# Moving small work between engines in a pipelined four-block attention and feed-forward kernel

### What is the reference?

```python
x = x + xattn0(layernorm(x), ctx, Wq, bq, Wk, bk, Wv, bv, Wo, bo)   # 8 heads of 8 channels, T = 256 positions
x = x + bit_ffn(layernorm(x), gate_w, gate_b, val_w, val_b, out_w, out_b)
x = x + xattn1(layernorm(x), ctx, mask)                              # masked softmax(x ctx^T / 16) ctx
x = x + ternary_ffn(x, w_gate_up, w_proj)                            # silu(gate) * up, RMS norm, projection

# xattn0: q, k, v are projections over the 64 channels; rotary, then softmax(q k^T / sqrt(8)) v
_apply_rotary: t * cos(pos) + concat([-t[half:], t[:half]]) * sin(pos)
# bit_linear: x is rounded to 8-bit steps with a scale per row, w to -1, 0, 1 times mean|w|
gamma_x = clip(max|x|, 1e-5); x_dq = round(x * 127 / gamma_x) * gamma_x / 127
```

### What does the change do?

Both projections are evicted by ScalarE with their bias (`pn`, `pc`), and GpSimd does both products with the tables (`r1`, `r2`). The first layer norm's application `xnP` goes from ScalarE to GpSimd. Small scale products of the quantisation go from VectorE to two GpSimd steps (`gs`, `os`), and a few products are folded into scales of weights. The context's transpose for the second attention is loaded from memory (`cT`, laid out by the host) and no longer made on TensorE. The 16 columns of maxima of both key halves are transposed at once. The lists of all engines are new in their order.

```diff
-                    for k in range(NK):
-                        m = nc.tensor.transpose(bank[0:NH, 128 * k:128 * k + 128], mx[:, p % 2, k, :], ident)
+                    m = nc.tensor.transpose(bank[0:NH * NK, 0:128], flat(mx[:, p % 2, :, :]), ident)
...
-                    for c in range(2 * NK):
-                        m = nc.tensor.transpose(bank[:, 128 * c:128 * c + 128],
-                                                (xnD, cB)[c // NK][:, 128 * (c % NK):128 * (c % NK) + 128], ident)
+                    for c in range(NK):
+                        m = nc.tensor.transpose(bank[:, 128 * c:128 * c + 128], xnD[:, 128 * c:128 * c + 128], ident)
...
+                elif name == "cT":
+                    after_apart(sp, "sc", p - 2)
+                    sp.dma_start(cT[:, p % 2, :, :], ctx_t[p]).then_inc(S[("cT_even", "cT_odd")[p % 2]], 16)
...
-                elif kind == "pc":
-                    after(act, "proj", p, 1)
-                    after(act, "r2", p - 1)
+                elif kind in ("pn", "pc"):
+                    by, dst, i = {"pn": ("r1", pn, 0), "pc": ("r2", pc, 1)}[kind]
+                    after(act, "proj", p, i)
+                    after(act, by, p - 1)
                     for f in range(2):
-                        m = nc.scalar.activation(pc[:, T * f:T * f + T], psW[:, BANK["proj1"], T * f:T * f + T],
-                                                 ACT.Identity, bias=qkb[:, 2 * f + 1:2 * f + 2])
+                        m = nc.scalar.activation(dst[:, T * f:T * f + T], psW[:, BANK[f"proj{i}"], T * f:T * f + T],
+                                                 ACT.Identity, bias=qkb[:, 2 * f + i:2 * f + i + 1])
...
-                elif kind == "xnP":
-                    after(act, "rsP", p)
-                    after(act, "proj", p - 1, 1)
-                    m = nc.scalar.activation(xnP[:], xP[:], ACT.Identity, scale=rsP[:, 1:2], bias=nmP[:])
...
-                elif kind in ("xnB", "xnD", "xnC"):
+                elif kind in ("xnP", "xnB", "xnD", "xnC"):
                     dst, src, nm, rs, ready, last_use = {
+                        "xnP": (xnP, xP, nmP, rsP, "rsP", "proj"),
...
                     m = nc.gpsimd.tensor_scalar(dst[:], src[:], nm[:], rs[:, 1:2], ALU.add, ALU.mult)
...
+                elif kind == "gs":
+                    sc = sB[:, p % 2, :]
...
+                    nc.gpsimd.tensor_scalar(sc[:, 4:5], sc[:, 1:2], gam_q[:, 0:1], 1.0, ALU.mult, ALU.mult)
+                    nc.gpsimd.tensor_scalar(sc[:, 7:8], sc[:, 1:2], sc[:, 1:2], gam_q[:, 2:3], ALU.mult, ALU.mult)
+                    m = nc.gpsimd.tensor_scalar(sc[:, 5:6], sc[:, 2:3], sc[:, 2:3], gam_q[:, 1:2], ALU.mult, ALU.mult)
+                elif kind == "os":
...
+                    m = nc.gpsimd.tensor_scalar(sc[:, 9:10], sc[:, 6:7], sc[:, 7:8], 1.0, ALU.mult, ALU.mult)
...
-                elif kind == "r2":
+                elif kind in ("r1", "r2"):
...
-                    m = nc.gpsimd.tensor_tensor(r2[:], pc[:].rearrange("p (a t) -> p a t", a=2),
-                                                sinT.unsqueeze(1).broadcast_to([P, 2, T]), ALU.mult)
+                    m = nc.gpsimd.tensor_tensor(dst[:], {"pn": pn, "pc": pc}[src][:].rearrange("p (a t) -> p a t", a=2),
+                                                by.unsqueeze(1).broadcast_to([P, 2, T]), ALU.mult)
...
-                    nc.vector.tensor_scalar(sc[:, 4:5], sc[:, 1:2], gam_q[:, 0:1], None, ALU.mult)
-                    nc.vector.tensor_scalar(sc[:, 5:6], sc[:, 1:2], sc[:, 1:2], gam_q[:, 1:2], ALU.mult, ALU.mult)
                     m = nc.vector.reciprocal(sc[:, 2:3], sc[:, 1:2])
...
-                elif kind == "r1":
...
-                        m = nc.vector.scalar_tensor_tensor(out=r1[:, f, :], in0=psW[:, BANK["proj0"], T * f:T * f + T],
-                                                           scalar=qkb[:, 2 * f:2 * f + 1], in1=cosT,
-                                                           op0=ALU.add, op1=ALU.mult)
...
-                    inner(1, nc.vector.tensor_scalar(sc[:, 6:7], sc[:, 3:4], sc[:, 5:6], 1e-5, ALU.mult, ALU.max))
-                    inner(2, nc.vector.reciprocal(sc[:, 7:8], sc[:, 6:7]))
-                    nc.vector.tensor_scalar(sc[:, 9:10], sc[:, 6:7], gam_q[:, 2:3], None, ALU.mult)
-                    m = nc.vector.tensor_scalar(sc[:, 8:9], sc[:, 7:8], sc[:, 5:6], 127.0, ALU.mult, ALU.mult)
+                    inner(1, nc.vector.tensor_scalar(sc[:, 6:7], sc[:, 3:4], sc[:, 5:6], 1.0 / 127.0, ALU.max, ALU.mult))
+                    m = nc.vector.reciprocal(sc[:, 8:9], sc[:, 6:7])
```

More of the change, by code:

```diff
@@ L25 @@
 U8 = mybir.dt.uint8
+I32 = mybir.dt.int32
 ALU = mybir.AluOpType
@@ new lines @@
+    "dve": """cl2:-1 amB:-3 mx4:0 sxB:-3 wx:-5 mx5:0 ct0:-3 hC0:-6 bsP:3 ra0:3 ct1:-3 rc:-2 mx6:0 mx7:0 hC1:-6 mx8:0
+           mx9:0 x4:-7 x3:-5 val:2 bsC:-5 ct2:-3 mvC:-5 mx10:0 mx11:0 mvP:3 gv:2 aB0:-3 cl1:1 mx12:0 mx13:0 x2:-4
+           mx14:0 bsD:-4 hB0:-3 fx1:0 aB1:-3 fx0:1 mvD:-4 mx15:0 cl0:2 bsB:-2 hB1:-3 ra2:2 mvB:-2 ra1:3 amH:-3 fx2:-2
+           bs:2 mx0:1 mx1:1 aC0:-5 mx2:1 aC1:-5 sx:-3 mx3:1""",
+    "act": """fr0:1 c2:1 E3:-1 xq:-3 pD:-5 tc2:-3 E4:-1 hr1:-4 E5:-1 pTc:-5 ab1:2 hi:1 c0:13 tc4:-5 c1:2 hh0:-6 E6:-1
+           E7:-1 tc3:-4 pn:2 sq:-6 rn0:2 E8:-1 tB0:-3 E9:-1 tc5:-5 fr1:1 mn:1 rn2:0 u0:-1 E10:-1 tc1:-2 xh:-5 hh1:-6
+           E11:-1 tB1:-3 E12:-1 x1:-2 E13:-1 pc:2 mxc:0 md:0 E14:-1 E15:-1 tc0:0 ab2:2 th0:-5 rn1:2 th1:-5 E0:0 E1:0
+           u1:-1 fr2:0 ab0:3 E2:0 xcTc:-4 hr0:-3 vst:2 xr:-2""",
@@ L90 @@
+    "pool": """qa0:2 r1:1 xb:-3 hq0:-4 rq:-3 gs:-3 rot:1 hq1:-4 qa2:0 rs:-5 qb2:-1 hl0:-6 os:-4 lo:1 rsC:-5 qa1:2 rsP:3
+           xnC:-5 om:-2 xl:-5 ms:-6 hl1:-6 rsD:-4 qb1:1 rsB:-2 qb0:2 xnP:3 xnB:-2 xnD:-4 r2:2""",
+    "sp": """kq:1 xT:-5 st:-7 cB:-4 xA:-1 hT:-6 cT:-3 xP:4 sg:-1 ov:-1 sm:12 br:1 cP:3 d1:-1 qT:-2 ht:-3 or:-1""",
 }
@@ new lines @@
+           proj0:7 ro:0 T5:4 S7:5 S8:5 bg0:2 T6:4 Bg0:2 tn5:0 T7:4 T8:4 S9:5 S10:5 pv0:4 pv1:4 bg1:2 T9:4 S11:5 T10:4
+           S12:5 Bg1:2 y:3 S13:5 bv0:2 T11:4 S14:5 Bd:1 bv1:2 S15:5 T12:4 T13:4 Bv0:2 Bv1:2 mxp:5 S0:6 S1:6 T14:4
+           T15:4 proj1:7 Cg0:0 pv2:4 S2:6 S3:6 T0:5 T1:5 pv3:4 xcT:1 Cg1:0 sc:1 S4:6 T2:5 Cu0:0 T3:5 T4:5 S5:6 pT:1
+           Cu1:0 ro:1 S6:6 T5:5 v:7 T6:5 S7:6 pv0:5 S8:6 T7:5 bg0:3 S9:6 Bg0:3 T8:5 pv1:5 S10:6 T9:5 S11:6 T10:5
+           proj0:8 S12:6 bv0:3 bg1:3 T11:5 bv1:3 S13:6 T12:5 Bg1:3 Bv0:3 Bd:2 Bv1:3 S14:6 S15:6 T13:5 T14:5 y:4
@@ new lines @@
+    "act": """wl0:0 vst:0 wl1:0 pn:0 pc:0 wl2:0 wl3:0 mn:0 c0:0 hi:0 c1:0 pn:1 ab0:0 pc:1 c2:0 ab1:0 ab2:0 rn0:0 hi:1
+           rn1:0 pn:2 fr0:0 mxc:0 vst:1 md:0 pc:2 E0:0 E1:0 tc0:0 E2:0 E3:0 E4:0 hi:2 E5:0 vst:2 E6:0 E7:0 E8:0 E9:0
+           E10:0 fr1:0 E11:0 E12:0 pn:3 E13:0 E14:0 E15:0 mxc:1 u0:0 md:1 rn2:0 u1:0 E0:1 E1:1 pc:3 E2:1 E3:1 E4:1
+           vst:3 E5:1 hi:3 E6:1 E7:1 fr2:0 E8:1 E9:1 pn:4 tc1:0 E10:1 E11:1 E12:1 E13:1 x1:0 u0:1 mxc:2 E14:1 E15:1
+           md:2 pc:4 xr:0 u1:1 E0:2 E1:2 xq:0 tc2:0 E2:2 E3:2 E4:2 E5:2 vst:4 hi:4 E6:2 E7:2 tB0:0 E8:2 E9:2 u0:2
+           E10:2 E11:2 pn:5 tB1:0 x1:1 mxc:3 E12:2 E13:2 md:3 pc:5 E14:2 E15:2 E0:3 E1:3 xr:1 u1:2 E2:3 hr0:0 xq:1
+           E3:3 hr1:0 tc3:0 E4:3 E5:3 vst:5 E6:3 E7:3 hi:5 E8:3 pn:6 tB0:1 E9:3 u0:3 E10:3 E11:3 tB1:1 E12:3 E13:3
+           x1:2 E14:3 E15:3 mxc:4 md:4 pc:6 u1:3 hr0:1 xcTc:0 xr:2 tc4:0 E0:4 pD:0 xq:2 E1:4 E2:4 pTc:0 hr1:1 E3:4
+           E4:4 vst:6 hi:6 E5:4 E6:4 tB0:2 E7:4 pn:7 E8:4 tc5:0 E9:4 u0:4 x1:3 xh:0 E10:4 E11:4 tB1:2 E12:4 E13:4
+           mxc:5 E14:4 E15:4 md:5 th0:0 pc:7 E0:5 E1:5 u1:4 xcTc:1 xr:3 xq:3 th1:0 E2:5 pD:1 hr0:2 pTc:1 E3:5 hr1:2
+           E4:5 E5:5 vst:7 E6:5 hi:7 E7:5 hh0:0 tB0:3 E8:5 u0:5 E9:5 E10:5 pn:8 xh:1 E11:5 E12:5 tB1:3 hh1:0 E13:5
+           E14:5 x1:4 E15:5 mxc:6 sq:0 md:6 pc:8 u1:5 th0:1 th1:1 xcTc:2 E0:6 xr:4 E1:6 xq:4 vst:8 E2:6 pD:2 E3:6
+           hr0:3 pTc:2 E4:6 hi:8 E5:6 E6:6 hh0:1 hr1:3 E7:6 E8:6 pn:9 tB0:4 E9:6 u0:6 E10:6 E11:6 E12:6 hh1:1 xh:2
+           x1:5 sq:1 E13:6 tB1:4 mxc:7 E14:6 E15:6 md:7 pc:9 u1:6 E0:7 E1:7 th0:2 hr0:4 th1:2 xcTc:3 E2:7 E3:7 hr1:4
+           vst:9 pD:3 hi:9 pTc:3 hh0:2 E4:7 E5:7 xr:5 xq:5 E6:7 E7:7 hh1:2 E8:7 E9:7 u0:7 pn:10 E10:7 tB0:5 E11:7
+           E12:7 x1:6 E13:7 mxc:8 xh:3 tB1:5 pc:10 E14:7 md:8 E15:7 sq:2 u1:7 E0:8 E1:8 th0:3 th1:3 E2:8 xr:6 hr0:5
+           E3:8 xcTc:4 E4:8 vst:10 xq:6 pD:4 E5:8 hr1:5 pTc:4 hi:10 E6:8 hh0:3 E7:8 hh1:3 pn:11 E8:8 tB0:6 E9:8 u0:8
+           E10:8 sq:3 E11:8 xh:4 tB1:6 E12:8 x1:7 E13:8 pc:11 mxc:9 md:9 E14:8 E15:8 th0:4 th1:4 E0:9 E1:9 u1:8 hr0:6
+           xcTc:5 vst:11 E2:9 xr:7""",
@@ new lines @@
+    "pool": """rsP:0 xnP:0 id:0 rsP:1 r1:0 r2:0 rot:0 xnP:1 lo:0 qa0:0 r2:1 r1:1 qa1:0 rot:1 rsP:2 xnP:2 lo:1 qb0:0 qb1:0
+           rsP:3 r1:2 r2:2 xnP:3 rot:2 lo:2 qa2:0 r1:3 rsP:4 xnP:4 r2:3 rot:3 qb2:0 lo:3 om:0 rsB:0 xnB:0 r1:4 rsP:5
```

(103 more changed lines are left out.)

329 lines of the change are left out of this document (114 added, 215 removed).

### What does the profiler show before the change?

How to read it: one execution, slowest core, us unless ns; L and a number is a source line. 1 busy time by engine, 2 the same in 40 slices (tenths; PEclk the granted TensorE clock), 3 DMA queues, 4 the chain that set the end, 5 groups by cost and what they waited for, 6 DMA issues and landing times. The chain is left out here.

```text
span 813.8 us, 21881 instructions
## 1 busy us (share of the span) xinstructions
PE 755.0 (93%) x6898; PEld 396.7 (49%) x6898; DVE 737.4 (91%) x1636; ACT 688.5 (85%) x1383; POOL 556.4 (68%) x1079
## 2 busy tenths in 40 slices
PE   2688999999999999999999999999999999999886
PEld 1233344444555555555555555555555445444443
DVE  3898798999999999999999999999999999988865
ACT  3788887979899999999999989999998888887644
POOL 3765646677777777777777777777776776667531
PEclk9555898999999999999999999999999999999999
DMA  8410222254535444454454454544443535434230
GB/s 297 144 52 21 70 64 69 71 106 86 127 83 118 112 112 116 108 117 116 116 112 112 113 118 106 112 112 112 104 116 101 105 87 117 101 79 97 62 69 21
DMA packets 197950, 82.57 MB, mean 101 GB/s; under 512 B 139710, under 2 KB 196670, under 8 KB 197836
## 3 DMA queue, kind: packets, MB, share of 16 engines
q1 hardware_dynamic: 193260, 74.63, 39.6%
...
## 5 line engine op out<-in xcount | busy, mean ns | idle before, releaser
L1132 DVE TENSOR_REDUCE mx<-psS 128x2 f32<-128x512 f32 x512 | 333.7, 679 | 20.1 <-PE psS L624 18.6
L807 ACT ACTIVATE prob<-psT 128x512 f32<-128x512 f32 x512 | 291.2, 602 | 25.0 <-PE psT L632 19.1
L646 PE MATMUL psW<-prob,vst 128*32 128x256 f32 x2048 | 142.9, 400 | 0.1
L624 PE MATMUL psS<-KQ 31*128 31x256 f16 x1024 | 137.6, 285 | 4.9 <-DVE mx L1132 3.9
L632 PE MATMUL psT<-KQ 32*128 32x256 f16 x1024 | 129.1, 280 | 6.5 <-ACT prob L807 3.3
L735 PE MATMUL psW<-guT,xT 128*128 128x512 bf16 x512 | 131.9, 386 | 3.2 <-DMA xT<-stage 2.3
L646 PEld LDWEIGHTS psW<-prob,vst 128*32 128x32 f32 x2048 | 55.0, 112 | 61.3 <-issue 32.9
L1032 POOL TENSOR_TENSOR stage<-stage 128x512 f16<-128x512 f32 x60 | 69.6, 1162 | 14.7 <-ACT stage L918 14.5
L735 PEld LDWEIGHTS psW<-guT,xT 128*128 128x128 f16 x512 | 42.9, 99 | 68.0 <-issue 32.6
L624 PEld LDWEIGHTS psS<-KQ 31*128 31x128 f16 x1024 | 40.6, 93 | 60.7 <-DVE mx L1132 38.5
L698 PE MATMUL psW<-tern,xqT 128*128 128x512 bf16 x256 | 69.5, 385 | 0.0
...
## 6 DMA issues: line engine op xcount, KB each, us to landing
...
```

Of the source, the lines that this page charges most:

```text
L624: m = nc.tensor.matmul(psS[:, n % 2, T * k:T * k + T], KQ[p % DEEP][r, 1, g, 128 * k:128 * k + 128], KQ[p % DEEP][r, 0, g, :], start=True, ...
L646: m = nc.tensor.matmul(bank[32 * j:32 * j + 32, :], vst[p % DEEP][:, k, 4 * n + j, :], prob[:, (4 * n + j) % 8, k, :], start=(k == 0), sto ...
L807: m = nc.scalar.activation(flat(prob[:, n % 8, :, :]), psT[:, n % 2, :], ACT.Exp, scale=float(HC) ** -0.5)
L1132: m = nc.vector.tensor_reduce(mx[:, p % 2, :, 4 * (n % 4) + n // 4], psS[:, n % 2, :].rearrange("p (c s) -> p c s", c=NK), AX.X, ALU.max)
```

### How long did it take before?

| | before |
|---|---|
| median of 3 runs | 819.47 us (817.03 to 821.35) |
| profiled execution | 815.65 us, span 813.8 us |
| PE busy | 755.0 us, 93% |
| DVE busy | 737.4 us, 91% |
| ACT busy | 688.5 us, 85% |
| POOL busy | 556.4 us, 68% |
| DMA queue q1, share of 16 engines | 39.6% |

### Faster or slower?

Change in run time: -1.2%.

The changed kernel takes 809.08 us (808.4 to 812.83, 4 runs), the kernel before 820.41 us (817.03 to 821.84, 4 runs): ratio 0.9883, 95% interval 0.985 to 0.9916. It is 1.2% faster, where 2.6% were forecast (819.5 to 798 us). The profiled execution of before (815.65 us) was quicker than any of these four, that of after took 808.4 us, so the spans of the two traces (813.8 and 806.3 us) differ by 7.5 us only, not by the 11.3 us of the medians.

What follows compares the result with a forecast made beforehand. TensorE and VectorE bound the loop together, then TensorE alone: the period falls 0.7 us to 20.7 us, over about 30 pairs 21 us off, so 819.5 becomes about 798 us, range 784 to 812.

Steps and rivals of the forecast that it cites:

- TensorE alone would remain as the bound: Loop over pairs of batches: after the change only TensorE limits, at about 20.7 us busy; period 20.7 us, 0.7 less.
- TensorE and VectorE pace the loop together: Loop before the change: the two full engines, 21.3 and 21.2 us busy per pair of 21.4 us, set the period.
- The loads after the change: Loop, per pair: ScalarE about even at 19.8 us; GpSimd from 16.7 up by 2.6 to 19.3 us.
- VectorE was forecast at 19.3 us: Loop, per pair: VectorE loses two rotation products (0.96 us) and four small scale products (some 0.9 us).
- TensorE was forecast to fall by 0.57 us per pair: Loop: TensorE loses both context transposes (0.38 us) and one of two maxima transposes (0.19 us), falling to about 20.7 us.
- waits would come back in four nearly full engines: Loop: against a 20.7 us period all four engines are above 93% full in fixed order, so some waits return; unpriced.
- its 0.7 us evenly over 30 pairs: Whole kernel: a period 0.7 us shorter over about 30 pairs of work takes 21 us off.
- The feared way to the slower side: Loop: GpSimd, 3 us per pair fuller, holds TensorE; period 21.7 us, about 828 us; slower by over 0.5% given 0.07.

### Why was the prediction wrong in size?

The direction was right and the size was not: 819.5 to 798 us was forecast, 2.6%, with a range up to 812 us; the kernel takes 809.1 us against 820.4 us, 1.2% less.

The main cause of the gain is that two engines that shared the limit were relieved together, TensorE of three transposes per pair and VectorE of 1.0 us of work per pair. Neither is enough and both are needed. With the three transposes given back to TensorE the kernel took 819.03 us (ratio to before 0.9967); with 1.0 us of VectorE work per pair given back it took 821.25 us (1.0016); with TensorE's part alone on the old kernel and its old lists 819.31 us (0.9983).

The step that failed is that TensorE alone would remain as the bound and the loop would follow its work down to 20.7 us a pair. After the change the undisturbed pairs repeat every 21.15 us (21.36 us before; this is called the short period below), and the mean over 17 pairs of the trace is 21.46 us (21.41 us before). The steps one by one:

- That TensorE and VectorE pace the loop together, at 21.3 and 21.2 us busy of 21.4 us per pair, was right; the three runs above show it.
- The loads after the change: ScalarE was forecast at 19.8 us and GpSimd at 19.3 us per pair; 273.7 and 268.8 us busy in 300 us, at 21.46 us a pair, are 19.6 and 19.2 us. Right.
- VectorE was forecast at 19.3 us and is at 20.16 us (342.77 us in 17 pairs); it lost 1.0 us, not 1.9 us. The sum took the mean durations, 479 ns twice and 204 to 264 ns four times. But the records of neighbouring operations overlap: from the start of the first of the two rotation products to the start of what followed them it was 0.80 us, not 0.96, and the four small ones together took about 0.56 us of the list, not 0.9. In the new list VectorE also stands idle more, 22.0 us in 17 pairs against 4.3 us before, that is 1.3 against 0.25 us per pair. Of this, 0.2 us is before the product that ends the second attention's block and 0.1 us before the aggregation of its statistics, both of which depend on the operation right ahead, and 0.34 us is before the second products of the gated block, for a cause that the profile doesn't show.
- TensorE was forecast to fall by 0.57 us per pair, by its busy time over those transposes, and the forecast took another 0.1 us from the time in which it was not busy. Its busy time per pair fell from 21.32 to 21.24 us. The run that gave the transposes back lengthened the short period by 0.27 us, from 21.15 to 21.42 us; from before to after it shrank by 0.21 us. The page "Perfetto Trace Analysis" of the Trainium skill, section "Identifying the Most-Contended Engine", says that TensorE's matmul busy share is no good measure of how near it is to its limit; the runs agree, 0.57 us of busy time having been worth 0.27 us.
- Had TensorE's work fallen further, the loop would not have followed either. Cutting 8 more matmuls (0.86 us per pair) out of the last projection left the changed kernel at 809.55 us, and cutting 4 wide ones (0.95 us per pair) out of the gate and value projections at 809.23 us, with short periods of 21.12 and 20.95 us. In both runs TensorE and VectorE wait for each other in most pairs, so that a stretch of the one's fixed list and a stretch of the other's make a ring that sets the period. The rings are 21.2 us and 20.95 us long, read from who waits for whom, about as long as TensorE's own list. That these rings are the only ones is argued, not shown.
- That waits would come back in four nearly full engines was foreseen without a price. In the two profiled executions they took the loop's whole gain: short period 21.36 to 21.15 us, but 17 pairs in 364.0 us before and 364.8 us after. TensorE stood idle for 3.7 us of these after and 1.5 us before. Most of it fell on few pairs, 1.55 us on one of 23.1 us, behind a transposing transfer of 4.05 us. The gain in these traces lies in the drain of the pipeline, 218.3 us before and 208.7 us after; with TensorE's work given back the drain took 214.7 us, with VectorE's 213.8 us. The prediction had spread its 0.7 us evenly over 30 pairs. The traces show only 7.5 us of a difference of 11.3 us between the medians; where the rest lies isn't known.
- The feared way to the slower side, GpSimd late in its list, showed only faintly: with 19.2 us of work it held TensorE in three of the pairs from 250 to 600 us, for 1.1 us in all and 0.7 us at most. Before the longest of these waits GpSimd had itself stood idle for 1.2 us. All operations of the new division of work in the old order took 867.0 us at best, but the long waits there were GpSimd's for ScalarE (31.2 us from 300 to 600 us) and ScalarE's for TensorE (20.6 us), not TensorE's for GpSimd.
